# Delta-rule inputs and chunk products: from looped pairs of sequences to unrolled pipelines over eight, with every block-diagonal operand written by ScalarE

## The diff under test

Both loops are unrolled over all eight sequences into one block each, with one semaphore clear at the end. Buffers that held a pair become single ones or rings of two over successive sequences, and the accumulators of the triangular products get banks of their own. In `delta_inputs` TensorE now issues the projections of k, q and beta of one sequence, then the products of the sequence before, then the projection of v; v is transposed straight to its place, without the GpSimd copy. In `delta_chunks` TensorE issues the products with the inverse of one sequence, then those with `att` and with k of the sequence before; `kbd` and `abd` are written by four ScalarE copies each, where they were one GpSimd and one VectorE multiplication; `uw` no longer shares memory with `vk`. (Removed lines stand in the listing above and are mostly cut here.)

```diff
@@ delta_inputs @@
-        y = ph.sb("y", [P, 2, 4, SEQ])
-        ps = ph.ps("ps", [P, 2, 4, SEQ])
+        y = ph.sb("y", [P, 4, SEQ])
+        ps = ph.ps("ps", [P, 4, SEQ])
+        ps_am = ph.ps("psam", [P, 2, 2, SEQ])
...
-        def section(block, b):
...
-        with nc.Fori(0, NSEQ // 2) as i:
-            with nc.Block() as block:
-                section(block, 2 * i)
-            clear(nc, ph.sems)
+        live = lambda b: 0 <= b < NSEQ
+        beta_of = lambda b: beta[:, b * N:(b + 1) * N]
+        ctx.callback(clear, nc, ph.sems)
+        block = ctx.enter_context(nc.Block())
+        @block.tensor
+        def _(pe):
+            def convolved(b, n, bank, ready, taken):
+                at_least(pe, taken, b)
+                for s in range(TAPS):
+                    mm = pe.matmul(ps[:, bank, s:], wt[:, n, TAPS - 1 - s, :], xnT[:, b * SEQ:(b + 1) * SEQ - s], start=(s == 0), stop=True,
+                                   skip_group_check=True)
+                mm.then_inc(ready, 1)
+            def gram(b):
+                pe.wait_ge(kbd_ready, H * (b + 1))
+                pe.wait_ge(kbq_ready, 2 * (b + 1))
+                at_least(pe, am_taken, 4 * (b - 1))
+                for n in range(N):
+                    width = 1 if n % 8 == 7 else 2
+                    mm = pe.matmul(ps_am[:, b % 2, n // 8, (n % 8) * 2 * C:(n % 8 + width) * 2 * C], kbd[:, n, :, :].rearrange("p h c -> p (h c)"),
+                                   kbq[:, n:n + width, :, :].rearrange("p n w d -> p (n w d)"), start=True, stop=True)
+                    if n % 8 == 7:
+                        mm.then_inc(am_ready, 1)
+            for at in range(NSEQ + 1):
+                if live(at):
+                    convolved(at, 1, K, k_ready, k_taken)
+                    convolved(at, 0, Q, q_ready, q_taken)
+                    at_least(pe, b_taken, at)
+                    pe.matmul(ps[:, B, :], w[:, 3, :], cols(xnT, at), start=True, stop=True).then_inc(b_ready, 1)
+                if live(at - 1):
+                    gram(at - 1)
+                if live(at):
+                    convolved(at, 2, V, v_ready, v_taken)
+        @block.scalar
+        def _(act):
+            def silu(b, bank, ready, turned, taken):
+                act.wait_ge(ready, b + 1)
+                at_least(act, turned, b)
+                act.activation(y[:, bank, :], ps[:, bank, :], ACT.Silu).then_inc(taken, 1)
+            def gate(b):
+                act.wait_ge(b_ready, b + 1)
+                at_least(act, b_turned, b)
+                act.activation(y[:, B, :], ps[:, B, :], ACT.Sigmoid).then_inc(b_taken, 1)
+            def square(b, which, turned):
+                act.wait_ge(turned, b + 1)
+                at_least(act, ss_ready, b)
+                act.activation(sq[:, which, :], yK[:, b % 2, which, :], ACT.Square).then_inc(squared, 1)
+            def root(b):
+                act.wait_ge(ss_ready, b + 1)
+                at_least(act, q_normed, b)
+                act.activation(rn[:], ss[:], ACT.Sqrt, bias=eps[:]).then_inc(root_ready, 1)
+            def spread(b):
+                act.wait_ge(kf_ready, b + 1)
+                at_least(act, am_ready, 2 * b)
+                for h in range(H):
+                    act.activation(kbd[:, :, h, :], chunks(kF[:]), ACT.Copy, scale=heads[:, h:h + 1]).then_inc(kbd_ready, 1)
+            for at in range(NSEQ + 1):
+                if live(at - 1):
+                    silu(at - 1, V, v_ready, v_turned, v_taken)
+                if live(at):
+                    silu(at, K, k_ready, k_turned, k_taken)
+                    silu(at, Q, q_ready, q_turned, q_taken)
+                    gate(at)
+                    square(at, 1, k_turned)
+                    square(at, 0, q_turned)
+                    root(at)
+                    spread(at)
...
+            def turn_v(b):
+                dve.wait_ge(v_taken, b + 1)
+                dve.transpose(cols(v, b), y[:, V, :]).then_inc(v_turned, 1)
...
+            def normed(b):
+                x = yK[:, b % 2]
+                dve.wait_ge(root_ready, b + 1)
+                dve.reciprocal(rn[:], rn[:])
+                dve.drain()
+                dve.tensor_tensor(chunks(x[:, 1, :]), chunks(x[:, 1, :]), bcast(rn[:, 1, :], C), ALU.mult).then_inc(k_normed, 1)
+                dve.tensor_tensor(chunks(x[:, 0, :]), chunks(x[:, 0, :]), bcast(rn[:, 0, :], C), ALU.mult).then_inc(q_normed, 1)
+                dve.drain()
+                at_least(dve, kbd_ready, H * b)
+                dve.transpose(kF[:], x[:, 1, :]).then_inc(kf_ready, 1)
+                dve.tensor_tensor(chunks(kb[:]), chunks(x[:, 1, :]), bcast(beta_of(b), C), ALU.mult)
+                at_least(dve, am_ready, 2 * b)
+                dve.transpose(kbq[:, :, 1, :], chunks(x[:, 0, :])).then_inc(kbq_ready, 1)
+                dve.drain()
+                dve.transpose(kbq[:, :, 0, :], chunks(kb[:])).then_inc(kbq_ready, 1)
+            def masks(b):
+                for g in range(2):
+                    dve.wait_ge(am_ready, 2 * b + g + 1)
+                    two = ps_am[:, b % 2, g, :].rearrange("p (n w d) -> p n w d", w=2, d=C)
+                    for which, dst in enumerate((tt, att)):
+                        dve.tensor_tensor(chunks(cols(dst, b))[:, 8 * g:8 * g + 8, :], two[:, :, which, :],
+                                          each_chunk(tri[:, which, :], 8), ALU.mult).then_inc(am_taken, 1)
+            for at in range(NSEQ + 1):
+                if live(at - 1):
+                    turn_v(at - 1)
+                if live(at):
+                    turn(at, 1, K, k_taken, k_turned, k_copied)
+                    turn(at, 0, Q, q_taken, q_turned, q_copied)
+                    turn_beta(at)
+                    sums(at)
+                    normed(at)
+                if live(at - 1):
+                    masks(at - 1)
...
@@ delta_chunks @@
-        vk = ph.sb("vk", [P, 2, N, 2, C])
-        uw = vk
-        tbd, kbd, abd = (ph.sb(n, [P, 2, N, H, C]) for n in ("tbd", "kbd", "abd"))
-        qp, qpT = ph.sb("qp", [P, SEQ]), ph.sb("qpt", [P, SEQ])
-        kw, kwT = qp, qpT
+        vk, uw = ph.sb("vk", [P, N, 2, C]), ph.sb("uw", [P, 2, N, 2, C])
+        tbd, kbd, abd = ph.sb("tbd", [P, N, H, C]), ph.sb("kbd", [P, 2, N, H, C]), ph.sb("abd", [P, 2, N, H, C])
+        qp, qpT, kw, kwT = (ph.sb(n, [P, SEQ]) for n in ("qp", "qpt", "kw", "kwt"))
...
-        with nc.Fori(0, NSEQ // 2) as i:
-            with nc.Block() as block:
-                section(block, 2 * i)
-            clear(nc, ph.sems)
+        ctx.callback(clear, nc, ph.sems)
+        block = ctx.enter_context(nc.Block())
+        @block.tensor
+        def _(pe):
+            def solved(b):
+                pe.wait_ge(vk_ready, 2 * (b + 1))
+                pe.wait_ge(tbd_ready, H * (b + 1))
+                at_least(pe, a_taken, 2 * (b - 1))
+                for n in range(N):
+                    mm = pe.matmul(ps_uw[place(b, n)], flat(tbd, n), wide(vk, n), start=True, stop=True)
+                    if n % 8 == 7:
+                        mm.then_inc(uw_done, 1)
+            def attended(b):
+                pe.wait_ge(abd_ready, H * (b + 1))
+                pe.wait_ge(uw_ready, 2 * (b + 1))
+                for n in range(N):
+                    mm = pe.matmul(ps_a[place(b, n)], flat(abd[:, b % 2], n), wide(uw[:, b % 2], n), start=True, stop=True)
+                    if n % 8 == 7:
+                        mm.then_inc(a_done, 1)
+            def carried(b):
+                pe.wait_ge(kbd_ready, H * (b + 1))
+                at_least(pe, k_taken, 2 * (b - 1))
+                for n in range(N):
+                    mm = pe.matmul(ps_k[place(b, n)], flat(kbd[:, b % 2], n), wide(uw[:, b % 2], n), start=True, stop=True)
+                    if n % 8 == 7:
+                        mm.then_inc(k_done, 1)
+            for at in range(NSEQ + 1):
+                if live(at):
+                    solved(at)
+                if live(at - 1):
+                    attended(at - 1)
+                    carried(at - 1)
+        @block.scalar
+        def _(act):
+            def spread(b, out, x, ready):
+                for h in range(H):
+                    act.activation(out[:, :, h, :], chunks(cols(x, b)), ACT.Copy, scale=heads[:, h:h + 1]).then_inc(ready, 1)
+            def take_uw(b):
+                at_least(act, k_done, 2 * (b - 1))
+                for g in range(2):
+                    act.wait_ge(uw_done, 2 * b + g + 1)
+                    act.copy(uw[:, b % 2, 8 * g:8 * g + 8, :, :], half(ps_uw, b, g)).then_inc(uw_ready, 1)
+            def take_q(b):
+                act.wait_ge(q_turned, b + 1)
+                act.copy(cols(q, b), qpT[:]).then_inc(q_copied, 1)
+            spread(0, tbd, tt, tbd_ready)
+            for at in range(NSEQ + 2):
+                if live(at):
+                    at_least(act, a_done, 2 * (at - 1))
+                    spread(at, abd[:, at % 2], att, abd_ready)
```

(161 more changed lines are left out.)

## The computation

```python
q = silu(causal_dw_conv(h @ Wq, conv_q_w))      # k and v_direct likewise; 4 taps
beta = sigmoid(h @ Wb)
q = l2norm(q); k = l2norm(k)                    # per head
v = v * beta[..., None]; kb = k * beta[..., None]
# q, k, v, kb in chunks of c = 32 tokens
attn = -(kb @ swapaxes(k, -1, -2)) * strict_low
for i in range(1, c):                           # rows of (I - attn)^-1
    attn[..., i, :] += where(col < i, attn[..., i, :] @ attn, 0)
attn_inv = attn + eye(c)
u = attn_inv @ v
w = attn_inv @ kb
def step(S, (q_i, k_i, u_i, w_i)):              # scan over the 16 chunks
    attn_loc = (q_i @ k_i.T) * incl_low
    u_i = u_i - w_i @ S
    o_i = q_i @ S + attn_loc @ u_i
    return S + k_i.T @ u_i, o_i
```

## Where the time went without the edit

| what | us |
|---|---|
| time, median of 3 (lowest, highest) | 3819.42 (3817.58, 3830.89) |
| the profiled execution's own time | 3811.48 |
| its span | 3809.7 |
| TensorE matmuls busy over the span | 2879.6 (76%) |
| VectorE, ScalarE, GpSimd busy | 2108.0, 1768.5, 1172.8 |
| mean granted TensorE clock | 0.862 |
| `delta_inputs` loop: first matmul to start of last mask product | 57.6 to 234.3 |
| one of its passes, stretch 147 to 191: TensorE, VectorE, ScalarE busy | 34.35, 19.70, 19.96 |
| `delta_chunks` loop: first ScalarE copy to end of last VectorE transpose | 345.9 to 486.4 |
| one of its passes, stretch 386 to 424: TensorE, VectorE, ScalarE, GpSimd busy | 23.38, 26.80, 9.31, 10.61 |
| one ScalarE copy of 512 columns out of PSUM (L470) or to `q` (L473) | 0.59, 0.62 |
| one VectorE multiplication into `vk` in the second pass: first, third (L483) | 3.93, 0.68 |

### Its profile

How to read it: one execution, slowest core, us unless ns; L and a number is a source line. 1 busy time by engine, 2 the same in 40 slices (tenths; PEclk the granted TensorE clock), 3 DMA queues, 4 the chain that set the end, 5 groups by cost and what they waited for, 6 DMA issues and landing times. The chain is left out here.

```text
span 3809.7 us, 48847 instructions
## 1 busy us (share of the span) xinstructions
PE 2879.6 (76%) x15668; PEld 1375.4 (36%) x15668; DVE 2108.0 (55%) x3822; ACT 1768.5 (46%) x3765; POOL 1172.8 (31%) x1105
## 2 busy tenths in 40 slices
PE   5767677646888688876788867548999499986688
PEld 2447671121222244442344433333444022222333
DVE  3455636734677266652466633445555388872577
ACT  4422245541565566654476753431223157776222
POOL 0023232312343288860488810132000433300000
PEclk8878887775798899998899988868999579998799
DMA  1033000004221000000000000000000312200000
GB/s 37 0 58 59 0 3 0 0 9 75 50 55 27 20 1 2 2 2 6 19 2 2 1 7 0 5 26 1 0 0 0 59 45 47 49 17 0 21 0 22
DMA packets 87297, 69.51 MB, mean 18 GB/s; under 512 B 42936, under 2 KB 80592, under 8 KB 86832
## 3 DMA queue, kind: packets, MB, share of 16 engines
q1 hardware_dynamic: 87088, 66.93, 8.5%
HBM read 47.51 MB, written 19.40 MB: 18 GB/s over the span
## 5 line engine op out<-in xcount | busy, mean ns | idle before, releaser
L1192 DVE TENSOR_REDUCE l3a_mx<-l3a_psa 128x1 f32<-128x512 f32 x512 | 320.3, 684 | 106.8 <-PE l3a_psa L1041 103.3
L1131 ACT ACTIVATE l3a_pt<-l3a_pss 128x512 f32<-128x512 f32 x512 | 270.4, 600 | 88.5 <-PE l3a_pss L1051 84.4
L1189 DVE CUSTOM_DVE_ANT_0 l1a_psa<-l1a_psa,l1a_maskw 128x384 f32<-128x384 f32 (+3 forms) x512 | 238.8, 520 | 128.1 <-PE l1a_psa L1041 126.2
L2058 PE MATMUL l1l_psm<-l1l_w,l1l_h 128*128 128x512 f32 x512 | 261.9, 636 | 36.3 <-POOLq L2275 33.8
L1131 ACT ACTIVATE l1a_pt<-l1a_pss 128x256 f32<-128x256 f32 (+3 forms) x512 | 189.7, 447 | 150.7 <-PE l1a_pss L1051 147.7
L2160 ACT ACTIVATE l1l_p<-l1l_pss,l1l_bias,l1l_rn 128x128 f32<-128x128 f32 x512 | 227.4, 454 | 32.7 <-DVE l1l_bias L2229 14.1
L1626 ACT ACTIVATE l2fx_sg<-l2fx_psa 128x512 f32<-128x512 f32 (+1 forms) x136 | 81.2, 597 | 244.0 <-PE l2fx_psa L1571 243.9
L2282 POOL TENSOR_TENSOR l1l_rn<-l1l_ss,l1l_half 128x16 f32<-128x16 f32 x64 | 187.1, 2924 | 9.7 <-issue 9.1
L2294 POOL TENSOR_TENSOR l1l_turnable<-l1l_prod 128x256 f32<-128x256 f32 x256 | 180.2, 725 | 31.1 <-issue 30.6
L2209 DVE TENSOR_REDUCE l1l_ss<-l1l_sq 128x8 f32<-128x512 f32 x128 | 87.4, 685 | 156.2 <-ACT l1l_sq L2143 155.8
L1041 PE MATMUL l3a_psa<-l3a_kst,l3a_qst 48*128 48x512 bf16 x512 | 145.6, 423 | 30.9 <-DMA l3a_kst<-l3a_scratch 24.3
(11 more groups left out here) (530 smaller groups left out, 6571.3 us busy)
## 6 DMA issues: line engine op xcount, KB each, us to landing
l1a_scratch<-l1a_parts SPq DMA_DIRECT2D x8, 768.0 KB, 3.5
l1a_qst<-l1a_scratch SPq DMA_DIRECT2D x96, 64.0 KB
l1a_kst<-l1a_scratch SPq DMA_DIRECT2D x96, 64.0 KB
l3a_scratch<-l3a_parts SPq DMA_DIRECT2D x8, 768.0 KB, 3.3
l3a_qst<-l3a_scratch SPq DMA_DIRECT2D x96, 64.0 KB
l3a_kst<-l3a_scratch SPq DMA_DIRECT2D x96, 64.0 KB
l0t_w<-in_L_attn_toeplitz SPq DMA_DIRECT2D x32, 80.0 KB, 2.1
l_a_scratch<-l0d_tt SPq DMA_DIRECT2D x1, 2048.0 KB, 6.3
```

The lines of the kernel that those rows point to most:

```text
L1131: act.activation(pt[:, n % NPT, g, q_from(kt):SEQ], ps_s[:, (n * G + g) % RING, q_from(kt):SEQ], ACT.Exp, scale=SCALE).then_inc(exped, 1)
L1189: dve.tensor_tensor_reduce(ps_a[:, (n * G + g) % RING, 0:wd], ps_a[:, (n * G + g) % RING, 0:wd], maskw[:, SEQ - wd:], 1.0, -3e38, ALU.add, ...
L1192: dve.tensor_reduce(of, ps_a[:, (n * G + g) % RING, 0:wd], AX.X, ALU.max).then_inc(a_taken, 1)
L2058: mm = pe.matmul(ps, h[:, b % 2, first:first + P], w[:, part * INNER:(part + 1) * INNER], start=True, stop=True)
```

## A guess before measuring

Both loops were taken to be bound by the order of dependent work inside a pass, leaving TensorE idle; overlap would save 50 us in the inputs and 35 in the chunks, together 85, giving 3734 us, range 3704 to 3778.

## Timing with the edit

The kernel now needs 2.4% less time.

| | us |
|---|---|
| time before, median (lowest to highest of 4) | 3825.2 (3817.6 to 3830.9) |
| time after, median (lowest to highest of 4) | 3732.2 (3729.7 to 3740.6) |
| ratio after to before | 0.9761, 95% interval 0.9738 to 0.9784 |
| profiled execution, its time and span, before | 3811.5, 3809.7 |
| profiled execution, its time and span, after | 3729.7, 3727.9 |

The two stages give back 53.0 and 39.5 us, 92.5 in all, and the medians differ by 93.0. The two profiled spans differ by only 81.8, because the profiled execution before lay 14 us under the median of its kernel: stages that the change does not touch ran 13 us shorter in it (3309 us from 500 to the end, against 3322 us from 405 to the end after). Stage lengths are the better measure here than spans.

What follows compares the result with a forecast made beforehand.

Steps and rivals of the forecast that it cites:

- each sequence costs what TensorE needs for it: Both unrolled loops: TensorE's work sets the time, 14.7 to 15 us a sequence in the inputs, 11 in the chunks.
- ScalarE's chains fit below: Inputs: ScalarE and VectorE chain of 12.7 us under TensorE's 14.7 to 15; chunks: ScalarE's 9.3 us under 11.
- the products at 3.68 us: Inputs stage: a sequence's 32 TensorE products take 3.68 us, not the 6.65 us at the low clock.
- Start and tail: Inputs: slow start and last chain bring 118 to about 127 us; chunks: first two sequences and tail add about 17.
- the periods (14.8 and 11): TensorE's us per sequence, inputs and chunks; eight times each gives 118 and 88 us.
- the 85 us forecast: Whole kernel: 50 us less in the inputs stage and 35 us less in the chunk stage.
- VectorE's slow `vk` multiplications: Chunk stage: two multiplications stretch beside the GpSimd spread where TensorE idles 11.6 us at each pass head.
- The way to a slower kernel: Both stages: TensorE at the low clock throughout, 29.5 and 22 us a sequence, 95 us more; slower by over 0.5%: 0.02.
- its sum of 3914 us: Whole kernel if TensorE stays at the low clock: stages of 236 and 176 us, 95 us more than now.
- the forecasts of 127 and 105 us: Stage times after unrolling: inputs about 127 us, 50 less; chunks 105 us against 140.5, 35 less.

## Afterwards

### Why the prediction was right, and where a term was off

**The cause.** The kernel became 93 us faster (ratio 0.9761) because TensorE no longer waits for the dependent ScalarE and VectorE chain of the sequence it works on: with the next sequence's k, q and beta projections issued ahead of a sequence's products, the inputs stage went from 177.1 to 124.1 us, and the chunk stage, ordered in the same way, from 140.5 to 101.0. Of these 92.5 us, 69.5 are idle time of TensorE and 23.0 are matmuls that run at a higher clock now that the gaps are gone. When in the changed kernel each sequence's products were put right behind its own projections, with unrolling, single semaphore clear and new buffers kept, the inputs stage took 194.3 us, longer than before the change. So unrolling without a neighbour's work ahead of the products gains nothing there.

**What the loop itself cost.** That run does not say that the barriers were free, since its order overlaps less than the looped kernel's did. The trace before gives an estimate: at each of the three restarts between passes of the inputs stage TensorE idled 2.2 us and its next 24 records took 12.23 us instead of 10.43. One of them, the idle time in brackets:

```profile
102.81 12.23 PE L233 MATMUL l0i_ps<-main_xnT,l0i_wt 128*128 x24 [2.22 <-PEq L50]
```

That is some 12 of the 53 us. The four waits of 7.83 us for `kbd`, with the slow products behind them, are 43; the two make 55, and the changed kernel's one wait of 2.58 us at the end accounts for about the difference. The old order without the loop was not tried, so the 12 us stay an estimate.

**The chunk stage.** Here 36.5 of the 39.5 us remained when GpSimd wrote `kbd` as before and the pipeline was kept, with `abd` still written by ScalarE (104.0 us). No run took the order alone out of this stage; that the overlap brings the gain is read from TensorE's rows, which go from a wait of 11.6 us at the head of each later pass to none from the second sequence's products on.

**TensorE bounds both pipelines.** The prediction said that once overlapped each sequence costs what TensorE needs for it: 14.7 to 15 us in the inputs stage and 11 in the chunk stage. Measured were 14.70 and 10.72, with TensorE busy 100% and 99% of the middle of each stage. The forecast that ScalarE's chains fit below held too: ScalarE's part of a sequence in the inputs stage, 12.7 us from its first table load to the end of the `kbd` copies, got a wait for TensorE of 1.96 us on top, and in the chunk stage, with ScalarE's three spreads (writes of a block-diagonal operand) and three copies in a sequence, TensorE had no gap.

**The clock.** The prediction priced the products at 3.68 us, the full-clock time, and not the 6.65 us that those of the second sequence of each pass took. They took 3.68 in every sequence but the last (3.79). In a pass before, TensorE idled 7.8 and 2.2 us, and the matmuls behind the gaps cost 4.8 us more than at the full clock (12.23 instead of 10.43, 6.65 instead of 3.68). These make up nearly all of 44.4 - 2 x 14.7 = 15.0 us a pass. By the Trainium skill, page "TensorE: Matmul & The Clock Gate", section on the HAM clock gate, the slow clock is the default and activity lifts it; the traces agree, with a granted clock of 1.00 through the gapless 110 us after, and 6.5 us at a mean granted clock of 0.56 for the products behind each 6.14 us gap when they were put behind their own projections. Not every gap brought the slow clock: behind the 2.58 us wait at the end of the inputs stage after, with 110 us of unbroken work ahead of it, the granted clock was 1.00.

**Terms that were mis-sized.** Start and tail were put at 9 us for the inputs and 17 for the chunks, with no row behind either; they were 124.1 - 8 x 14.70 = 6.5 and 101.0 - 8 x 10.72 = 15.2. With the rounding of the periods (14.8 and 11) that makes the 85 us forecast too small by 7.5 us: 92.5 measured by stages. The forecast time of 3734 us and the measured 3732 lie closer than this by luck: the forecast took its saving from 3819 us, while the two medians that the ratio compares are 3825 and 3732. The saving is the honest comparison, 85 forecast against 93.

**What the prediction lumped together.** It named VectorE's slow `vk` multiplications beside GpSimd's spread as a reason for the chunk stage's idle time, but gave the move of that spread to ScalarE no price of its own. In the looped kernel that move alone (only `kbd` to ScalarE) shortened the chunk stage by 21.6 us, to 118.9, and the kernel by 0.52% (0.28 to 0.77). In the pipelined kernel it is worth 3 us of the stage, all of it at the start (104.0 us with `kbd` back on GpSimd, 101.0 without), and nothing that can be measured in the whole kernel, which took 3729.7 us against 3732.2. The 39.5 us of the stage are thus not a sum of two independent parts: the pipeline hides most of what the move removes. Whether `abd` back on VectorE would also be hidden was not tried.

**The way to a slower kernel.** It was said to be TensorE at the low clock, 29.5 us a sequence in the inputs stage; its sum of 3914 us left out the start and tail, 26 us, that the forecast had added. It did not come about, but with each sequence's products right behind its own projections 23.8 us a sequence were measured, 17 us longer for the stage than before. In no view of these two stages was the clock low through a whole sequence; the stretches that ran slow stood behind waits, so the low clock came with a lost overlap and not apart from it.

### What to carry to other kernels

Where a stage is a chain through three engines, price the pipeline by the busiest engine's rows at the full clock, and check that each other engine's chain per step, table loads included, is shorter; the forecasts of 127 and 105 us for the two stages here met 124.1 and 101.0. Then look at the instruction order of that busiest engine: it must have a neighbour's work queued ahead of every wait. In the inputs stage here, unrolling with each sequence's products right behind its own projections was a loss (194.3 us against 177.1). A cost removed in a serial kernel and the overlap that would hide it are not to be added up.

### What the runs showed of the hardware

- A VectorE multiplication with both inputs in SBUF took 3.93 and 4.08 us beside GpSimd's two multiplications (7.61 us together) and 0.68 alone; a subtraction of the same kind took 2.55 instead of 0.69. In the same microseconds VectorE's copies out of PSUM (0.41) and its transposes (0.71) were not slowed. The Trainium skill, page "SBUF — State Buffer", section "Who interferes with whom", says that VectorE instructions with two SBUF inputs contend with GpSimd instructions that read SBUF, and those with one at most do not, outside the modes that use both ports; the traces agree on both halves.
- It goes the other way too. In the changed inputs stage GpSimd's copy of `k`, issued beside VectorE's normalising multiplications, takes 1.01 us against 0.61 before, when it ran beside none of them. It costs nothing: TensorE's 14.70 us a sequence hold.
- A stage that no edit touches varied between single executions: the first attention layer's products spread over 347 us in the profile before, 352 after, and 369 in the execution profiled with only the new inputs stage. Its cause was not looked into. It is more than some of the effects sought here, which is why they are read from stage lengths.
